# Tokens four to a partition in a feed-forward, attention, feed-forward kernel, with another order of the first transfers

### What does this kernel compute?

```python
def layernorm(x): return (x - mean(x)) / sqrt(var(x) + 1e-5)
def ffn(x):
    x_prev = x moved on by one token, the first of each sequence is 0
    xr, xk = mu_r * x + (1 - mu_r) * x_prev, mu_k * x + (1 - mu_k) * x_prev
    return sigmoid(xr @ W_r.T) * (square(relu(xk @ W_k.T)) @ W_v.T)
def attn(x):                                # 16 heads of 16 channels
    q, k, v = x @ Wq, x @ Wk, x @ Wv
    energy = einsum('nahd,nbhd->nab', over the heads of one sequence: 16 x 16)
    out = softmax(energy / 4) @ v           # reshaped from (head, token, 16) to (token', 256)
    return out @ Wo + bo
x = x + 0.5 * ffn(layernorm(x))
x = x + attn(layernorm(x))
x = x + 0.5 * ffn(layernorm(x))
```

### What does the change do?

Tokens lie four to a partition, s = 4 p + t, in the load of x and the store of the output. Each transpose writes its 128 columns with a step of four, so that PSUM holds the tokens in their order, as before. Where the mix and the attention's heads are split, the split reads the columns in order with a step of four and writes them tile by tile, so that the products read as before. SyncE's queue loads x's first half, then the identity (the first 128 columns of the masks), then waits for both halves of the first sequence before it issues any weight; the remaining masks are loaded behind the last of x, with waits for them ahead of their first use. ScalarE waits for mu later, and normalizes its half of the first pass before it splits the first weight.

```diff
-    x_t = x.rearrange("b (t p) c -> b p t c", p=P)
-    out_t = out.rearrange("b (t p) c -> b p t c", p=P)
+    x_t = x.rearrange("b (p t) c -> b p t c", p=P)
+    out_t = out.rearrange("b (p t) c -> b p t c", p=P)
...
+        def in_order(columns):
+            return columns[:, :, :].rearrange("p n (q t) -> p n t q", t=T) if len(columns.shape) == 3 \
+                else columns.rearrange("p (q t) -> p t q", t=T)
+        def by_tile(columns):
+            return columns[:, :, :].rearrange("p n (t q) -> p n t q", t=T) if len(columns.shape) == 3 \
+                else columns.rearrange("p (t q) -> p t q", t=T)
         def chan(ps):
             return ps[:, :].rearrange("p (n s) -> p n s", n=N)
         d_low, d_high = (ps_d[:, h * S:(h + 1) * S].rearrange("p (n c) -> p n c", n=N) for h in range(2))
-        constants_in, mu_in_done = signal("constants_in", 16), signal("mu_in_done", 16)
+        ident_in, constants_in, mu_in_done = signal("ident_in", 16), signal("constants_in", 16), signal("mu_in_done", 16)
...
             eng.wait_ge(*mixed_h[j].at(q))
-            eng.tensor_tensor(mix_l[s][j][:, :, :], mix[s][j][:, :, :], mix_h[s][j][:, :, :].bitcast(F32),
+            eng.tensor_tensor(by_tile(mix_l[s][j]), in_order(mix[s][j]), by_tile(mix_h[s][j]).bitcast(F32),
...
                 eng.wait_ge(*o_done.at(b - 1))
-            copy(heads_t_h[:, :, :], heads_t[:, :, :]).then_inc(heads_t_h_made[HEADS_HIGH_BY[b]].sem, 1)
+            copy(by_tile(heads_t_h), in_order(heads_t)).then_inc(heads_t_h_made[HEADS_HIGH_BY[b]].sem, 1)
...
             load_x(sp, 0, 0)
+            sp.dma_start(ident, masks[:, 0:P]).then_inc(ident_in.sem, 16)
+            for h in range(2):
+                sp.wait_ge(*x_in[h].at(0))
             load_weight("fk", f_wk, raw["fk"])
             load_x(sp, 1, 0); load_x(sp, 1, 1)
             load_weight("fr", f_wr, raw["fr"]); load_weight("fv", f_wv, raw["fv"])
             load_x(sp, 2, 0); load_x(sp, 2, 1)
             load_weight("k", wk, raw["k"])
             load_x(sp, 3, 0); load_x(sp, 3, 1)
+            sp.dma_start(constants[:, P:2 * P + H], masks[:, P:2 * P + H]).then_inc(constants_in.sem, 16)
...
                     pe.wait_ge(*made(t // 2, t % 2 + 1))
-                    done = pe.transpose(ps[:, c * S + t * P:c * S + (t + 1) * P], z[:, t, c * P:(c + 1) * P], ident)
+                    done = pe.transpose(in_order(ps[:, c * S:(c + 1) * S])[:, t, :], z[:, t, c * P:(c + 1) * P], ident)
...
                 pe.wait_ge(*score_part_made.at(b))
+                if b == 0:
+                    pe.wait_ge(*constants_in.at(0))
...
             warm(29)
-            pe.wait_ge(constants_in.sem, 16)
+            pe.wait_ge(ident_in.sem, 16)
...
                 act.wait_ge(*zt_done.at(q, c + 1))
+                if q == 0:
+                    act.wait_ge(*mu_in_done.at(0))
...
                     act.wait_ge(*(k_done if j == "k" else r_done).at(q - 2))
-                act.activation(mix_h[s][j][:, c, :], mix[s][j][:, c, :], ACT.Copy).then_inc(mixed_h[j].sem, 1)
+                act.activation(by_tile(mix_h[s][j][:, c, :]), in_order(mix[s][j][:, c, :]), ACT.Copy).then_inc(mixed_h[j].sem, 1)
...
             load_x(act, 0, 1)
-            for dst, src, done in ((mu[:, :, :], mu_in, mu_in_done), (constants[:, :], masks, constants_in)):
-                act.dma_start(dst, src).then_inc(done.sem, 16)
+            act.dma_start(mu[:, :, :], mu_in).then_inc(mu_in_done.sem, 16)
             act.wait_ge(halves_set.sem, 1)
             act.activation(row_sum[:, :], minus_half[0:H, 0:1], ACT.Tanh)
-            act.wait_ge(mu_in_done.sem, 16)
-            split_high("fk"); normalize_f(0, 1); scale(0, "k", 0); scale(0, "k", 1); split_high("fr")
+            normalize_f(0, 1); split_high("fk"); scale(0, "k", 0); scale(0, "k", 1); split_high("fr")
...
                 dve.wait_ge(*g_done.at(b))
+                if b == 0:
+                    dve.wait_ge(*constants_in.at(0))
...
                 dve.wait_ge(*shared_at(heads_t_h_made, HEADS_HIGH_BY, b))
-                dve.tensor_tensor(heads_t_l[:, :, :], heads_t[:, :, :], heads_t_h[:, :, :].bitcast(F32),
+                dve.tensor_tensor(by_tile(heads_t_l), in_order(heads_t), by_tile(heads_t_h).bitcast(F32),
```

### Where does the old version spend its time?

One profiled execution on the slowest core, in us unless ns is written; L12 is line 12 of the kernel. 1 busy time (PEld: TensorE's weight loads), 2 busy tenths in 40 slices (PEclk: granted clock), 3 DMA queues, 4 the chain that ended last, 5 costly groups with the idle time before them and its releaser, 6 DMA issues.

```text
span 152.1 us, 3618 instructions; the slowest of 8 cores (148.2 to 152.1 us)
## 1 busy us (share of the span) xinstructions
PE 143.4 (94%) x1038; PEld 133.7 (88%) x1038; DVE 120.6 (79%) x276; ACT 101.0 (66%) x173; POOL 66.0 (43%) x60
## 2 busy tenths in 40 slices
PE   6967999999999999989999999999999999999990
PEld 6966979799978999978999988999979999989990
DVE  0068899998995788996988979789777699978674
ACT  3016999999894997205993166695576977799520
POOL 1042567583665760883209637900054604700040
PEclk9996999999999999999999999999999999999999
DMA  3999700000000000000000000000000000007015
GB/s 66 210 283 293 239 23 2 0 0 4 0 0 2 4 2 0 2 4 0 0 0 4 0 2 4 0 0 0 4 2 0 0 6 0 0 8 263 9 69 207
DMA packets 5825, 6.52 MB, mean 43 GB/s; under 512 B 560, under 2 KB 4912, under 8 KB 5808
## 3 DMA queue, kind: packets, MB, share of 16 engines
q1 hardware_dynamic: 5248, 5.90, 12.5%
q10 hardware_dynamic: 560, 0.40, 1.2%
HBM read 4.20 MB, written 2.10 MB: 41 GB/s over the span
## 4 chain that ended last, share of the span: by engine, by line
PE 86%; DMA 4%; DVE 4%; issue 2%; POOL 1%; ACT 1%; DVEq 0%; ACTq 0%; POOLq 0%
PE ps_c L328 12%; PE ps_a L328 11%; PE ps_d L342 8%; PE ps_d L398 7%; PE ps_c L336 6%; PE ps_a L336 6%; PE ps_c L313 5%; DMA res<-in_x 4%; PE ps_b L305 4%; PE ps_b L328 4%; PE ps_b L313 3%; PE ps_a L305 3%; PE ps_a L462 3%; PE ps_b L336 3%; PE ps_c L319 2%
## 5 line engine op out<-in xcount | busy, mean ns | idle before, releaser
L678 DVE BATCH_NORM_STATS2 stats<-res 128x6 f32<-128x256 f32 x32 | 11.4, 412 | 6.4 <-DMA res<-in_x 6.2
L272 POOL TENSOR_TENSOR res<-res,gate 128x512 f32<-128x512 f32 x5 | 7.1, 1418 | 21.0 <-DVE gate L724 21.0
L847 POOL TENSOR_SCALAR neg_mean<-mean_var 128x4 f32<-128x4 f32 x8 | 1.8, 228 | 30.4 <-DVE mean_var L684 30.4
L524 ACT ACTIVATE z_f<-res,shift,rstd 128x256 f32<-128x256 f32 x22 | 11.8, 601 | 1.7 <-POOL shift L853 1.7
L485 PE MATMUL ps_d<-blank 128*128 128x128 f32 x74 | 11.4, 327 | 1.4 <-POOL blank L855 1.4
L485 PEld LDWEIGHTS ps_d<-blank 128*128 128x128 f32 x74 | 11.2, 244 | 1.4 <-issue 1.4
L234 POOL TENSOR_TENSOR mix0r_l<-mix0r,mix0r_h 128x1024 fp32r<-128x1024 f32 x4 | 10.0, 2505 | 4.1 <-ACT mix0r_h L560 4.1
L398 PE MATMUL ps_d<-z_a 128*128 128x256 f32 (+1 forms) x64 | 11.2, 328 | 0.1
L398 PEld LDWEIGHTS ps_d<-z_a 128*128 128x128 f32 x64 | 10.0, 191 | 1.3 <-issue 0.5
L241 DVE TENSOR_TENSOR act_l<-act_k,act_h 128x1024 fp32r<-128x1024 f32 x8 | 9.7, 1216 | 1.3 <-ACT act_k L578 1.3
L264 POOL TENSOR_TENSOR res<-res,bo_all 128x1024 f32<-128x1024 f32 x4 | 9.5, 2385 | 2.8 <-ACT z_a L524 2.7
(11 more groups left out here) (218 smaller groups left out, 508.6 us busy)
## 6 DMA issues: line engine op xcount, KB each, us to landing
res<-in_x SPq DMA_DIRECT2D x7, 256.0 KB, 8.1
out<-res SPq DMA_DIRECT2D x7, 256.0 KB, 2.7
res<-in_x ACTq DMA_DIRECT2D x1, 256.0 KB, 6.8
w_fk<-in_f_wk SPq DMA_DIRECT2D x1, 256.0 KB, 7.0
w_fr<-in_f_wr SPq DMA_DIRECT2D x1, 256.0 KB, 9.5
w_fv<-in_f_wv SPq DMA_DIRECT2D x1, 256.0 KB, 7.1
w_k<-in_wk SPq DMA_DIRECT2D x1, 256.0 KB, 6.8
wq_d<-in_wq SPq DMA_DIRECT2D x1, 256.0 KB, 8.3
```

The costliest lines, as they stand in the source:

```text
L272: eng.tensor_tensor(stream, stream, gate[q % 2][:, part, :], ALU.add).then_inc(added[ADD_BY[2 * q + h]].sem, 1)
L524: act.activation(z[:, t, :], res[b][:, t, :], ACT.Identity, scale=rstd[n, b][:, t:t + 1], bias=shift[n, b][:, t:t + 1]).then_inc(made.sem, 1)
L678: dve.bn_stats(stats_of[n, b][:, t, :], res[b][:, t, :]).then_inc(stat[n].sem, 1)
```

### How fast was the old version?

| | before |
|---|---|
| time, median of 3 runs | 153.06 us (152.77 to 153.08) |
| the profiled execution's own time | 153.67 us |
| its span on the slowest core | 152.1 us (cores: 148.2 to 152.1) |
| TensorE busy | 143.4 us, 94% |
| VectorE, ScalarE, GpSimd busy | 120.6 (79%), 101.0 (66%), 66.0 us (43%) |
| low part of a mix (128x1024): on VectorE, on GpSimd | 1.22 us, 2.4 us |
| end of the blank products ahead of the first transpose | 10.1 us |
| loads of the first sequence's second half, and of the masks: issue to landing | 6.8 us, 9.1 us |

### What was predicted before the run?

TensorE was taken to bound most of the span, leaving gains only at the start: 153.06 - 2.1 - 0.5 + 0.2 + 0.1 = 150.8 us, rounded up, range 149.6 to 154.0.

### Did it help?

The kernel now needs 9.6% more time.

| | before | after |
|---|---|---|
| time, median | 153.07 us (152.77 to 153.37, 4 runs) | 167.59 us (167.41 to 167.79, 4 runs) |
| ratio | | 1.096, 95% interval 1.094 to 1.098 |
| span of the profiled execution | 152.1 us (cores 148.2 to 152.1) | 166.2 us (cores 164.3 to 166.2) |
| busy: TensorE, VectorE, ScalarE, GpSimd | 143.4, 120.6, 101.0, 66.0 us | 147.8, 130.7, 118.1, 74.5 us |

The kernel is 14.5 us slower. Parts 1 and 2 of the page after (busy us, share, instructions; then 40 slices of 4.2 us): ScalarE has gained 17.1 us of work, VectorE 10.1, GpSimd 8.5, and TensorE is no longer full in the middle. Its granted clock (PEclk) dips once, to a mean of 0.79 between 62 and 70 us; TensorE had idled for 1.4 us between 58 and 66.

The account below looks back on a forecast made before the run.

Parts of the forecast that it names:

- TensorE bounds the middle: From 24 to 140 us TensorE is busy 114.9 of 116 us; the change can only add time there.
- small delays: Strided reads in the splits, 1.22 us on VectorE and 2.4 on GpSimd, were to cost 0.1 us of the gain.
- GpSimd's share of 43%: How busy GpSimd is, noted beside its strided split reads of 2.4 us, for which with VectorE's 0.1 us was taken off.
- The strongest way to slower: Strided PSUM writes doubling 96 transposes of 0.19 us: 18 us added, 169 in all; a sign-turning cost got chance 0.2.
- 2.1 us earlier by the transfers: At the start, with weights held back, x's first batch would be in near 5.2 us instead of 7.35.
- 0.5 by the clock: At the start, less idling of TensorE keeps its clock up for transposes and warming matmuls: about 0.5 us gained, an estimate.
- less 0.2: The first product's weights, issued at 5.3 us instead of 1.5, land just ahead of their split: 0.2 us off the gain.

### Why was the prediction wrong?

The main cause of the 14.5 us is the step of four elements (16 bytes) with which the splits read SBUF. It takes ScalarE's 128x512 split from 0.63 to 1.15 us, 32 times, and its two splits of the heads from 1.06 to 2.09; VectorE's low parts from 1.22 to 2.0 us, and GpSimd's from 2.4 to 2.9. With these reads straight and everything else of the change kept, the kernel took 151.8 us instead of 167.6; its operands then hold tokens in the wrong places, but the work is the same. ScalarE's part, with two copies of VectorE, is the larger: with the high parts alone straight it took 157.3 us, with the low parts alone straight 162.6.

The prediction had 150.8 us, a gain of 2.3; the time went the other way, far outside its range. Point by point:

- That TensorE bounds the middle and the change can only add there: right. That the other engines had room for it is what failed. The prediction took off 0.1 us for "small delays" by strided splits on VectorE and GpSimd. It left out ScalarE, whose 32 splits of the mix lie between a transpose and the product that reads them, and it priced no slower split at all. The term of 0.1 us measured 15.8. GpSimd's share of 43% said nothing on it. The added 17.1 us on ScalarE, 10.1 on VectorE and 8.5 on GpSimd do not add up to the loss, but the splits lie behind one another in each pass (transpose, scale, mix, high part, low part, product), and TensorE's new waits name them; that the hand-made order of the instructions had hidden just the old durations is how these waits are read here, not a separate finding. On the slowest core TensorE was idle for 18.4 us instead of 8.7: 6.6 instead of 1.1 between 24 and 140 us, and more at both ends. The other 4.4 us of the longer span are busy time, 147.8 instead of 143.4 us for the same 1038 products, and with straight reads this was gone too (142.4). Part of it lies between 62 and 70 us, where the granted clock was 0.79 after TensorE had idled; the rest was not taken apart.
- That the splits' strided reads cost next to nothing: this had no row behind it. The one row of a strided operand was VectorE's low part of the attention's transposed tokens, which reads PSUM with a step at 680 ns where a straight one takes 688; it was given for the transposes' writes to PSUM. It holds after the change too (682 ns), but it says nothing on the splits, which read SBUF. The Trainium skill, "SBUF — State Buffer", section "Specifications (TRN2)", has lines of 16 bytes of which at least two accesses have to hit the same one for the full bandwidth; the runs agree, with a step of 8 bytes at 0.61 us and of 16, 32 and 64 bytes at 1.1 to 1.3 us on ScalarE. By that rule the splits would have been slowed.
- The strongest way to slower was to be the transposes' strided write into PSUM, with 169 us. The time came near to it, 167.6, by coincidence and for another reason: the transposes took 278 ns instead of 274, and the kernel that kept their strided writes and split straight had them at 274 and no loss; from the first product to the end of the last its slowest core took 131.5 us, as did the slowest core of before with 131.6. The Trainium skill, "PSUM — Partial Sum Buffer", section "Specifications (TRN2)", says that access which isn't contiguous slows matmuls significantly; for these 96 float32 transposes, written with a step of 16 bytes, the trace doesn't agree, and the measurement decides.
- The start: 2.1 us earlier by the transfers, 0.5 by the clock, less 0.2. On the profiled slowest core this nearly held: its first product moved from 16.7 to 14.3 us, and the granted clock stayed at 1.00 through the transposes. The weights of the first product landed 3.0 us after their issue at 4.7, earlier than forecast, and their split did not wait for them. But of these 2.4 us only 1.4 are measured with the whole change and straight splits (151.8 against 153.2 us, ratio 0.989, 0.980 to 0.997), and with the new order alone 0.5 us that can't be told from nothing (0.997, 0.993 to 1.001). The sum was worked out on one core of eight. In the one profiled execution of each kernel, the cores of before began their first product between 12.9 and 16.7 us, in about the order in which x had landed for them; with the order alone they did so from 13.1 to 15.1, and with the layout too and straight splits from 13.3 to 14.3. So the cores that had been early gained nothing, the two earliest lost 1.1 to 1.7 us (from 12.9 to between 14.0 and 14.6), and the slowest came down to them. Whether the layout, with its longer rows in the transfers of x, gives part of the 1.4 us stays open; the intervals of these two kernels overlap.

### What carries over to other kernels?

An access pattern with a step is priced by the memory and the engine that it touches: look for a row with the same memory, engine and step, and where there is none, leave room in the range for a doubling of each instruction that gets the step (the most seen here was 98%). Count all engines that get it, ScalarE too, since a helper that reads harmless can stand 32 times between a transpose and its product. If an order has to change, change it where it is free: here in the transposes' writes to PSUM and in reads from PSUM, not in SBUF at 16 bytes or more. And a gain read from the slowest core's start has to be held against the other cores: those that started early had nothing to gain.

### What did the runs show of the hardware?

- ScalarE, float32, 128x512 in SBUF: 0.61 to 0.68 us straight or with a step of 8 bytes; 1.1 to 1.3 us with a step of 16, 32 or 64 bytes read, or of 16 bytes written, or both at once.
- VectorE, float32, 128x1024, two sources: 1.22 us straight or with one source at a step of 8 bytes; 2.0 us with one source, both sources or the output at 16, 2.2 with one source at 32. Its copy of 128x1024 went from 0.69 to 1.08 us.
- GpSimd, the same operation, while VectorE ran nothing with two sources in SBUF: 2.4 us straight or with a step of 8 bytes, 2.9 us with one source at a step of 16 or 64 bytes (3.15 once at 32), 4.2 us with both, 2.4 us with the output at 16 bytes. The Trainium skill, "GPSIMD Engine Reference", section "7. Performance pitfalls for Q7 kernels", gives half as much again for SBUF reads with a step over 8 bytes; the bound agrees with these runs, the size here is 22% with one of two sources strided (2.40 to 2.93 us).
- GpSimd and VectorE lengthen each other where both run an operation with two sources in SBUF: the one that begins second takes longer. GpSimd's low part took 3.73 us instead of 2.93 behind a VectorE operation that overlapped it by 0.96 us, and 2.81 instead of 2.40 at an overlap of 0.56; VectorE's addition of 128x512 took 3.06 us instead of 0.69 behind GpSimd's low part.
- TensorE writes a float32 transpose with a step of 16 bytes into PSUM in 272 to 283 ns (means of groups), against 272 to 274 straight at full clock, and VectorE reads PSUM with a step of 64 bytes at full rate (682 ns for 128x512).
